# Third layer's self attention: one GpSimd power of 21 columns a tile in place of two powers

**Trace summary.** One profiled execution on the slowest core, in us unless ns is written; L12 is line 12 of the kernel. 1 busy time (PEld: TensorE's weight loads), 2 busy tenths in 40 slices (PEclk: granted clock), 3 DMA queues, 4 the chain that ended last, 5 costly groups with the idle time before them and its releaser, 6 DMA issues.

```text
span 5123.1 us, 141541 instructions
## 1 busy us (share of the span) xinstructions
PE 4636.7 (91%) x50169; PEld 3674.2 (72%) x50169; DVE 3186.1 (62%) x9634; ACT 2153.6 (42%) x5339; POOL 1874.5 (37%) x2812
## 2 busy tenths in 40 slices
PE   6999999989989999896969998777999989988999
PEld 4777777779957777675647776675577768876776
DVE  5777777756646666555546665775466657874443
ACT  2444444422224444342225554432255555543333
POOL 3555555521013333344534443980044435430000
PEclk9999999989989999997979999898899999988999
DMA  2000000060001110000221110002111100007665
GB/s 72 18 18 18 18 17 18 18 174 3 2 13 30 32 30 29 5 0 19 69 79 34 33 33 21 0 0 71 46 34 33 33 21 0 0 0 135 141 144 133
DMA packets 105945, 204.23 MB, mean 40 GB/s; under 512 B 13475, under 2 KB 44579, under 8 KB 104763
## 3 DMA queue, kind: packets, MB, share of 16 engines
q1 hardware_dynamic: 101139, 192.04, 14.5%
q0 software_dynamic: 4608, 9.51, 0.5%
HBM read 187.71 MB, written 23.31 MB: 41 GB/s over the span
## 4 chain that ended last, share of the span: by engine, by line
PE 76%; DVE 9%; issue 6%; ACT 4%; POOL 3%; DMA 1%; DVEq 0%; POOLq 0%; SPq 0%; ACTq 0%
PE psum_banks L563 6%; PE psum_banks L3123 6%; PE psum_banks L3132 5%; PE psum_banks L568 5%; PE psum_banks L628 4%; PE psum_banks L672 4%; PE psum_banks L679 3%; PE psum_banks L1648 3%; PE psum_banks L632 3%; PE psum_banks L1683 2%; PE psum_banks L2129 2%; PE psum_banks L2803 2%; PE psum_banks L1624 2%; ACT scratch L1766 1%; PE psum_banks L2116 1%
## 5 line engine op out<-in xcount | busy, mean ns | idle before, releaser
L795 DVE TENSOR_REDUCE scratch<-psum_banks 128x2 f32<-128x514 f32 x768 | 531.0, 691 | 410.3 <-PE psum_banks L563 406.3
L714 ACT ACTIVATE scratch<-psum_banks 128x512 f32<-128x512 f32 x768 | 458.7, 597 | 491.7 <-PE psum_banks L573 479.0
L568 PE MATMUL psum_banks<-scratch 32*128 32x128 f32 x6144 | 639.1, 310 | 8.1 <-ACT scratch L714 6.1
L563 PE MATMUL psum_banks<-scratch 32*128 32x257 f32 x3072 | 576.5, 440 | 50.1 <-DVE scratch L796 50.0
L568 PEld LDWEIGHTS psum_banks<-scratch 32*128 32x128 f32 x6144 | 476.2, 185 | 17.4 <-ACT scratch L714 8.6
L563 PEld LDWEIGHTS psum_banks<-scratch 32*128 32x128 f32 x3072 | 255.4, 188 | 273.1 <-issue 172.7
L3132 PEld LDWEIGHTS psum_banks<-w_L_ffn_down,scratch 128*128 128x128 f32 (+1 forms) x2560 | 335.1, 193 | 156.3 <-issue 127.5
L3123 PE MATMUL psum_banks<-scratch,w_L_ffn_up 128*128 128x512 f32 (+1 forms) x752 | 381.4, 602 | 9.0 <-DVE scratch L3310 9.0
L3310 DVE TENSOR_TENSOR scratch<-scratch 128x512 f32<-128x512 f32 x304 | 210.2, 692 | 269.9 <-ACT scratch L3176 232.5
L3176 ACT ACTIVATE scratch<-psum_banks 128x512 f32<-128x512 f32 x320 | 190.9, 598 | 430.2 <-PE psum_banks L3123 430.1
L573 PE MATMUL psum_banks<-shift_T,own_batch 32*128 32x128 bf16 x3072 | 351.2, 214 | 0.0
(11 more groups left out here) (499 smaller groups left out, 12297.1 us busy)
## 6 DMA issues: line engine op xcount, KB each, us to landing
scratch<-route_T SPq DMA_DIRECT2D x136, 512.0 KB, 7.5
scratch<-in_ctx SPq DMA_DIRECT2D x99, 514.0 KB, 3.5
scratch<-in_ctx_rows SPq DMA_DIRECT2D x130, 128.0 KB, 2.1
scratch<-route_T SPq DMA_DIRECT2D x8, 1024.0 KB, 9.5
expert_rows<-in_ctx SPq DMA_DIRECT2D x20, 260.0 KB, 12.2
expert_out<-in_ctx SPq DMA_DIRECT2D x8, 512.0 KB, 11.5
scratch<-expert_out SPq DMA_DIRECT2D x8, 512.0 KB, 6.7
scratch<-expert_rows SPq DMA_DIRECT2D x16, 195.0 KB, 2.6
```

The source lines that it names most:

```text
L563: return pe.matmul(S[:, g % 2, :], qbd[q, t.odd, (s // 2) * P:(s // 2 + 1) * P], kT_of[q, t.odd, s // 2, :], start=True, stop=True)
L568: return pe.matmul(W[:, g % 2, c * P:(c + 1) * P], kT_of[q, t.odd, b, c * P:(c + 1) * P], qbd[q, t.odd, b * P:(b + 1) * P], start=True, st ...
L714: act.activation(pT[:, b % 2, 2 * h:2 * h + 2].rearrange("p t c q -> p t (c q)"), W, ACT.Exp).then_inc(exp_ready.sem, 1)
L795: dve.tensor_reduce(parts[:, r.t.odd, 2 * h:2 * h + 2, 0, b], S, X_AXIS, ALU.max, negate=True)
```

**Starting point.**

| what | us |
|---|---|
| median of 3 executions | 5108.85 (5105.2 to 5116.12) |
| the profiled execution, its own time | 5124.98 |
| its span in the trace | 5123.1 |
| busy in 220 us of the stage (3210 to 3430): TensorE | 172.89 |
| the same: VectorE | 173.38 |
| the same: ScalarE | 92.67 |
| the same: GpSimd | 208.68 |

**Computes.**

```python
def _layernorm(x, axis=-1, eps=1e-05):
    m = jnp.mean(x, axis=axis, keepdims=True)
    v = jnp.var(x, axis=axis, keepdims=True)
    return (x - m) / jnp.sqrt(v + eps)

def _L2_attn_ref(x, w_q, w_k, w_v, w_o):
    ...
    def _rms_norm(x, eps=EPS):
        return x * jax.lax.rsqrt(jnp.mean(jnp.square(x), axis=-1, keepdims=True) + eps)
    ...
    q = (x @ w_q).reshape(B, S, N_HEADS, HEAD_DIM)      # 16 heads of 8
    k = (x @ w_k).reshape(B, S, N_KV, HEAD_DIM)         # 4 heads of 8
    v = (x @ w_v).reshape(B, S, N_KV, HEAD_DIM)
    q = _rms_norm(q)
    k = _rms_norm(k)
    cos, sin = _rope_cos_sin(S, HEAD_DIM)
    q = _apply_rope(q, cos, sin)
    k = _apply_rope(k, cos, sin)
    ...
    scores = jnp.einsum('bhqd,bkhd->bhqk', q, k) / np.sqrt(HEAD_DIM).astype(np.float32)
    scores = jnp.tanh(scores.astype(jnp.float32) / CAP) * CAP
    ...                                                 # causal mask
    probs = jax.nn.softmax(scores, axis=-1)
    y = jnp.einsum('bhqk,bkhd->bqhd', probs, v).reshape(B, S, N_HEADS * HEAD_DIM)
    return y @ w_o

x = x + _L2_attn_ref(_layernorm(x, axis=-1), ...)
```

**Change tried.** The layer norm's variance plus epsilon is now written by VectorE into a 21st column of `ms`, and the GpSimd power takes 21 columns into `r`: 20 roots of tile t+2 and the layer norm's root of tile t+3. GpSimd's own addition and its one-column power are left out of the rounds; only ahead of the first full round a one-column power of its own makes the first root. VectorE's normalisation of a tile reads its root from the 21st column of `r` and waits for the power of the round before. VectorE's program order is kept; it has one more addition, and one more wait of its own for the mean and variance ahead of it.

```diff
--- before.py
+++ after.py
@@ -875,7 +875,7 @@
         more = {"pr": [P, 512], "pT": [P, 512], "rs": [P, 16], "rr": [P, 16], "w": [P, 16, 4], "om": [P, 2, 512],
                 "outT": [P, 2, P], "qbd": [P, 2, 512], "nm": [P, 16]}
         more.update({"L1": {"qT": [P, 2 * P], "lat": [64, P], "kv": [P, 512], "vm": [P, 2, 1024]},
-                     "L2": {"qkv": [P, 2, 192], "ra": [P, 160], "rb": [P, 160], "sq": [P, 160], "ms": [P, 20], "r": [P, 20],
+                     "L2": {"qkv": [P, 2, 192], "ra": [P, 160], "rb": [P, 160], "sq": [P, 160], "ms": [P, 21], "r": [P, 21],
                             "kvx": [P, 2 * P], "qkT": [P, 2 * P], "kbd": [P, 512], "vm": [P, 2, 512], "D": [P, 512],
                             "E": [P, 512]},
                      "L3": {"qkvT": [P, 3 * P], "sq": [P, 2 * P], "kbd": [P, 3, 512], "abd": [P, 512],
@@ -902,12 +902,15 @@
         if kind == "L1":
             return (["max"] * has.own + ["stats"] * has.third + ["rs", "rr"] * has.own)
         if kind == "L2":
-            return (["cos", "sin", "low", "high"] * has.coming + ["stats"] * has.third + ["rr", "w"] * has.turned
+            return (["cos", "sin", "low", "high"] * has.coming + ["stats", "mean"] * has.third + ["rr", "w"] * has.turned
                     + ["ms"] * has.after)
         return (["E"] * has.own + ["rr", "w"] * has.turned + ["R", "max"] * has.own + ["stats"] * has.third)
 
     chain = Steps(k.sig("vector_step"), plan, chain_steps)
-    var, rstd, xn, pool_step = (PerTile(k.sig(n), 1) for n in ("ln_var_ready", "ln_rstd_ready", "xn_ready", "pool_ln_step"))
+    var, rstd, xn, pool_step = (PerTile(k.sig(n), 0 if kind == "L2" and n in ("ln_rstd_ready", "pool_ln_step") else 1)
+                                for n in ("ln_var_ready", "ln_rstd_ready", "xn_ready", "pool_ln_step"))
+    if kind == "L2":
+        first_rstd = Once(k.sig("first_rstd_ready"), 1)
     xT_written, xT_read, qkv_written, qkv_read, mid_written = (
         PerTile(k.sig(n), 1) for n in ("xT_written", "xT_read", "qkv_written", "qkv_read", "mid_written"))
     mid_read = PerTile(k.sig("mid_read"), 1) if kind != "L3" else None
@@ -964,8 +967,6 @@
 
         def one(r):
             t = r.t + 1
-            if kind == "L2" and r.third:
-                normal(r.t + 3)
             if kind == "L1":
                 if r.coming:
                     pool.wait_ge(mid_read.sem, mid_read.at(t, 1))
@@ -977,10 +978,17 @@
                     pool.wait_ge(mid_read.sem, mid_read.at(t, 1))
                     pool.wait_ge(scores_written.sem, scores_written.at(r.t, 1))
                     rows_by_head(pool, s["kbd"], s["qkT"][:, P:2 * P], k.c("quad")).then_inc(spread.sem, 1)
+                if r.third and not r.after:
+                    pool.wait_ge(var.sem, var.at(r.t + 3, 1))
+                    pool.tensor_tensor(s["r"][:, 20:21], s["ms"][:, 20:21], k.minus_half[:, 0:1], ALU.pow
+                                       ).then_inc(first_rstd.sem, 1)
                 if r.after:
+                    n = 21 if r.third else 20
+                    if r.third:
+                        pool.wait_ge(var.sem, var.at(r.t + 3, 1))
                     pool.wait_ge(ms_ready.sem, ms_ready.at(r.t + 2, 1))
                     pool.wait_ge(rotated.sem, rotated.at(t, 1))
-                    pool.tensor_tensor(s["r"][:, :], s["ms"][:, :], k.minus_half[:, 0:20], ALU.pow).then_inc(rms_ready.sem, 1)
+                    pool.tensor_tensor(s["r"][:, 0:n], s["ms"][:, 0:n], k.minus_half[:, 0:n], ALU.pow).then_inc(rms_ready.sem, 1)
             if kind == "L3":
                 if r.coming:
                     pool.wait_ge(sq_ready.sem, sq_ready.at(t, 1))
@@ -1257,15 +1265,25 @@
             if r.third:
                 link(dve.bn_stats(k.stat[:, :], k.X[:, (r.t + 3).index(), :]), r, "stats")
                 dve.memset(k.carrier[:, :], 0.0)
-                dve.bn_aggr(k.meanvar[:, :], k.stat[:, :]).then_inc(var.sem, 1)
+                if kind != "L2":
+                    dve.bn_aggr(k.meanvar[:, :], k.stat[:, :]).then_inc(var.sem, 1)
+                    return
+                link(dve.bn_aggr(k.meanvar[:, :], k.stat[:, :]), r, "mean")
+                dve.tensor_scalar(s["ms"][:, 20:21], k.meanvar[:, 1:2], 1e-5, None, ALU.add).then_inc(var.sem, 1)
 
         def normalised(r):
             if r.after:
                 t = r.t + 2
-                dve.wait_ge(rstd.sem, rstd.at(t, 1))
+                if kind != "L2":
+                    dve.wait_ge(rstd.sem, rstd.at(t, 1))
+                elif t.i is None and t.o == 0:
+                    dve.wait_ge(first_rstd.sem, first_rstd.at(1))
+                else:
+                    dve.wait_ge(rms_ready.sem, rms_ready.at(t + -1, 1))
+                root = s["r"][:, 20:21] if kind == "L2" else k.rstd[:, 0:1]
                 dve.wait_ge(xT_written.sem, xT_written.at(t + -1, 1))
-                dve.tensor_scalar(k.xn[:, :], k.X[:, t.index(), :], k.meanvar[:, 0:1], k.rstd[:, 0:1],
-                                  ALU.subtract, ALU.mult).then_inc(xn.sem, 1)
+                dve.tensor_scalar(k.xn[:, :], k.X[:, t.index(), :], k.meanvar[:, 0:1], root, ALU.subtract, ALU.mult
+                                  ).then_inc(xn.sem, 1)
 
         def over_sums(r):
 
@@ -1363,8 +1381,8 @@
                                   ).then_inc(probs_ready.sem, 1)
             if r.after:
                 dve.wait_ge(qkv_read.sem, qkv_read.at(r.t + 2, 1))
-                link(dve.tensor_reduce(s["ms"], s["sq"].rearrange("p (h d) -> p h d", d=8), X_AXIS, ALU.add), r, "ms")
-                dve.tensor_scalar(s["ms"], s["ms"], 0.125, 1e-5, ALU.mult, ALU.add).then_inc(ms_ready.sem, 1)
+                link(dve.tensor_reduce(s["ms"][:, 0:20], s["sq"].rearrange("p (h d) -> p h d", d=8), X_AXIS, ALU.add), r, "ms")
+                dve.tensor_scalar(s["ms"][:, 0:20], s["ms"][:, 0:20], 0.125, 1e-5, ALU.mult, ALU.add).then_inc(ms_ready.sem, 1)
             if r.coming:
                 t = r.t + 1
                 dve.wait_ge(mid_read.sem, mid_read.at(t, 1))
```

**Predicted.** The prediction took a loop between GpSimd's power and VectorE to bound the round; 0.17 + 1.4 - 0.35 = 1.2 us a round, times some 31 rounds, is 38 us slower: 5147 us, range 5132 to 5161.

**Outcome.** Run time went up by 1.0%.

The changed kernel takes 5164.24 us (median, 5163.6 to 5169.41) against 5112.11 us before (six executions of each): 1.0101 times as long, with a 95% interval of 1.009 to 1.0112. It is 52 us slower; the forecast was 38 slower, and the time lies 3 us above its range.

The account below looks back on a forecast made before the run.

Parts of the forecast that it names:

- what bounds the round: A loop between GpSimd and VectorE: 7.41 us from one 20-column power to the next, 3.92 of it the power.
- The prediction's way to the other side: Time saved on GpSimd covers the normalisation's wait: round 0.6 us shorter, kernel 5090 us; chance of faster by over 0.2% 0.04.
- the price of the 21st column: In GpSimd's wide power, one more column adds 0.17 us, so the power takes 4.09 us.
- the work moved behind the power: VectorE's normalisation, residual, statistics and copy now start after the power, so the scaling by the roots comes 1.4 us later.
- the last step of the sums of squares: On VectorE (L1367), the part that waited for GpSimd's spreading of the keys gives back about 0.35 us a round.
- the steps behind the scaling would keep their lengths: Keys' transposes, their spreading and the sums of squares shift with the scaling; only 0.35 us of waiting was given back.

**Why the prediction had the way right and the size too small.**

**The main cause.** The normalisation of a tile now waits for the wide power of the round before. VectorE keeps its order, so residual, statistics, copy and normalisation, which used to run while the power ran, stand between the power's end and the scaling by its roots, and the next power waits for VectorE's work behind that. With this wait alone added to the kernel before, both powers kept, it took 5151.97 us, 1.0076 times as long (1.0056 to 1.0095), and the distance from one wide power to the next, which is one round, rose from 7.53 to 8.71 us on average. That is 35 us of the 52 that the change cost. A second cause adds to it: a product of VectorE now meets one of GpSimd and stalls. With one of that product's inputs moved out of SBUF the stall went, and the mean round of the changed kernel fell from 9.33 to 8.86 us.

**Right: what bounds the round.** The prediction read the round as a loop between GpSimd's wide power and VectorE, from the 7.41 us between two powers and from VectorE's waits. After the change it is still that loop: GpSimd idles 2.15 us ahead of the spreading of the values and 1.07 ahead of the power, so the 0.69 us power that was taken from it shortens nothing. The prediction's way to the other side, that the time saved on GpSimd would cover the new wait, fell with that.

**Right: the price of the 21st column.** Worked out as 0.17 us for one more column of the power; measured 0.14 in the rounds compared (4.06 us against 3.92) and 0.18 between the means of all rounds (4.07 against 3.89).

**Nearly right: the work moved behind the power.** The prediction summed 1.4 us for the normalisation, residual, statistics and copy; in the changed kernel's usual round of 9.31 us it is 1.24 from the normalisation to the scaling, and 0.26 from the power's end to the normalisation in place of 0.03, together 1.47 more. It gave back 0.35 for the last step of the sums of squares, which no longer waits for GpSimd's spreading of the keys; measured 0.48. That this term fits is luck: with the stall described next taken away, the step took 0.67 to 0.77 us in 26 of 31 rounds, as in the kernel before (0.67), so the 0.48 came with the stall.

**Wrong: the steps behind the scaling would keep their lengths.** This is the step that failed, and with it the size: 1.2 us a round against 1.90 in the usual round (7.41 to 9.31) and 1.80 on average. The prediction carried 3.46 us of VectorE's steps over from the old round as they stood. One of them, the product of 64 columns that spreads the reciprocals (L1293 after, L1275 before), rose from 0.22 us to 1.07, and the step behind it came 0.86 later. It starts 0.04 us after GpSimd's spreading of the values and ends 0.07 after that has ended: the two meet. The Trainium skill, "SBUF — State Buffer", section "Who interferes with whom", states that a VectorE instruction with two inputs in SBUF contends with a GpSimd instruction that reads SBUF; its section "SBUF: two separate sides" adds that whichever of the two starts first has the shared ports for the whole instruction and the other blocks. The trace agrees for this product: with the reciprocals written to PSUM, so that one input was left in SBUF, it took 0.23 us while GpSimd's spreading ran. In that kernel the mean round was 8.86 us, 1.33 over the kernel before and near the forecast of 1.2.

**Why they meet now.** Before, GpSimd did its small addition and the one-column power between the wide power and the spreading of the values, and that held the spreading back until the product had begun. In the kernel with the wait alone, where these two still run, the product takes 0.23 us. In the changed kernel with the two put back, their result unused, it is 0.23 us again and the mean distance of the powers 9.01 us in place of 9.33. So leaving the small power out, which was to be a gain, is what let the product and the spreading meet. It is not shown that the kernel is shorter with the two put back: its time (5167.67 us; 1.0092, 1.0076 to 1.0108) can't be told from the changed kernel's (1.0101, 1.009 to 1.0112), and other steps grew in its trace, the spreading of the keys to 1.49 us and the sums' last step to 0.67.

**The two causes hide one another.** With residual and statistics taken ahead of the wait, the kernel still took 5162.55 us: VectorE came earlier and its masking of the weights ran into the spreading of the keys, 1.53 us in place of 0.73. With the product's stall taken away alone, by its input in PSUM, it took 5157.43; there, in 15 of 31 rounds, the masking and the spreading of the keys started within 0.01 us of each other and the spreading took 1.58 or 1.59 us in place of 1.04. With both it took 5141.12, 1.0041 times the kernel before (1.0028 to 1.0054), and 8.28 us from power to power; so without the stall the order alone is worth 0.58 us a round (8.86 to 8.28). Each edit alone gave back 0.2 to 0.5 us a round, both together 1.05. Of the rest, 0.75 us a round, 0.14 is the wider power; no run takes the remainder apart. In the trace the path from the normalisation over TensorE and ScalarE to the spreading of the keys, 2.83 us, begins only when the power has ended, where before it began 1.86 us ahead of that end.

**TensorE's clock** was granted at 0.80 of full speed from 3210 to 3430 us, 0.93 before (means over its two levels, 2.4 and 1.2 GHz), with 986 matmuls recorded in that time in place of 1231. It is not what closed the usual round: in the round of 9.31 us the projections that the sums of squares need had been read by ScalarE 1.98 us (3365.27 to 3367.25) before VectorE came to them. In the six rounds of 9.7 to 9.8 us, where it was granted at 0.67 to 0.77, TensorE does come late: GpSimd's spreading of the keys waits 0.34 to 1.08 us for ScalarE's read of the transposed keys, and the sums' last step (0.67 us in place of 0.18, five rounds) or the masking (1.11 in place of 0.73, one round) is longer for it. That is some 2.6 us of the 56.

**What to carry to other kernels.**

Merging two instructions merges their dependencies: the early consumer of the small one now waits for the large one, and an engine with a fixed order holds back all that stands behind that consumer. So a merge is priced by what ran during the large instruction and must now run after it, before any gain is counted on an engine that has just stopped being the bottleneck. And when steps move against each other, the lengths of the steps are not carried over: look for products of VectorE with two inputs in SBUF that now start just after one of GpSimd, since a short one can take the length of the other, as the 0.22 us product did here beside one of 1.04.

**What the hardware showed that was not expected.**

The wide power does not hold VectorE's products: of its 4.06 us (3358.54 to 3362.60) VectorE's two products of the rotation, both inputs in SBUF, take 0.71 us together and have ended 2.92 us before the power does. The stall shows with GpSimd's products of 512 columns. So the rule of the Trainium skill, "SBUF — State Buffer", section "SBUF: two separate sides", that whichever starts first has the shared ports for the whole instruction, is not borne out for this power, and the traces decide. A step with one input in SBUF is held as well: the last step of the sums, 0.18 us when nothing is beside it, takes 0.94 us in the kernel with residual and statistics ahead of the wait and the reciprocals in PSUM, and ends 0.04 us after the spreading of the keys. GpSimd's power took 0.69 us for one column in the kernel before and 0.56 with the wait alone (means), 3.92 for 20 and 4.06 for 21, so by these figures a column is worth about 0.14 to 0.18 us.
